# All later embedding tiles turned by DMA, longer groups of sums, and smaller weight pieces in a pairwise-interaction tower

### What does this kernel compute?

```python
e = stack([tbl_f[ids[:, f]] for f in range(40)], axis=1)      # 2048 x 40 x 64
p, q = e[:, rowidx], e[:, colidx]                             # all pairs i < j: 780
z = einsum('bie,fie,bif->bi', p, param, q)                    # 2048 x 780
h = concatenate([z, dense_ctx], axis=1)                       # 796
h = maximum(h @ W_top1 + b_top1, 0)                           # 512
h = maximum(h @ W_top2 + b_top2, 0)                           # 256
y = h @ W_top3                                                # 1
```

### What does the change do?

Every tile of index 8 or higher is turned by DMA, which adds the first four tiles of chunks 1, 2 and 3; the two row buffers become one so that those slots can be turned too, with the fields in DMA order for tiles turned by DMA and in TensorE order for the others. The first tower matrix is loaded in parts, one behind each of the next weight pieces. A group sums 12 blocks where it summed 8, with 13 product slots where there were 12. A weight piece holds 9 blocks where it held 12. The lists of places are new.

```diff
-PIECE = 12
+PIECE = 9
-PROD_SLOTS = 12
+PROD_SLOTS = 13
...
-SUMS = 2 * COLS
+SUMS = 3 * COLS
...
-Z_FIRST = [0, 7, 13, 19, 25, GROUPS]
+Z_FIRST = [0, 5, 9, 14, 18, GROUPS]
...
-TILE_AT = [-29, -22, -22, -7, -5, 3, 4, 4, 17, 22, 34, 43, 56, 64, 72, 88, 95, 111, 131, 172]
-STEP_AT = [32, 53, 88, 102, 126, 141, 165]
-TURN_LAG = 14
-GROUP_LAG = [3, 5, 3, 3, 7, 5, 4, 8, 8, 8, 7, 5, 3, 6, 3, 6, 6, 4, 4, 8, 6, 8, 6, 5, 4, 6, 5, 5, 6, 6, 3, 5, 2]
+TILE_AT = [-30, -26, -25, -15, -14, -11, -1, 11, 16, 22, 32, 43, 52, 67, 71, 79, 93, 130, 140, 143]
+STEP_AT = [36, 56, 92, 103, 138, 149, 171]
+TURN_LAG = 15
+GROUP_LAG = [8, 6, 3, 6, 3, 8, 8, 5, 3, 4, 7, 8, 5, 3, 4, 7, 7, 7, 6, 6, 5, 6]
...
 def by_dma(tile):
-    return tile % TILES >= (FIXED if tile >= TILES else FIRST_TURNED)
+    return tile >= FIRST_TURNED
...
-        rows = sb("rows", [P, 2 * FIXED, BT, 2, E])
-        ring_rows = sb("ring_rows", [P, G_SLOTS, 2, BT, E])
+        rows = sb("rows", [P, 2 * FIXED + G_SLOTS, BT * 2 * E])
...
+        def fields(tiles, slots, t):
+            if by_dma(tiles[0]):
+                return rows[:, slots, :].rearrange("p k (f t e) -> p k f t e", f=2, t=BT)[:, :, :, t, :]
+            return rows[:, slots, :].rearrange("p k (t f e) -> p k t f e", f=2, t=BT)[:, :, t, :, :]
...
                 sp.dma_start_transpose(
                     words[:, :, :].rearrange("p f (t b) -> p (f t) b", b=P),
-                    ring_rows[:, slot - 2 * FIXED, :, :, :].rearrange("p f t e -> p (f t e)").bitcast(U16),
+                    rows[:, slot, :].bitcast(U16),
                 ).then_inc(words_turned, 16)
...
                 if piece == MLP_BEHIND:
-                    for dst, src in ((b1[:, :], b1c), (b2[:, :], b2c), (w3[:, :], w3c), (w2[:, :, :], w2p),
-                                     (w1[:, :], w1z)):
+                    for dst, src in ((b1[:, :], b1c), (b2[:, :], b2c), (w3[:, :], w3c), (w2[:, :, :], w2p)):
                         sp.dma_start(dst, src).then_inc(mlp_in, 16)
+                if MLP_BEHIND < piece <= MLP_BEHIND + ZT:
+                    part = slice((piece - MLP_BEHIND - 1) * H1, (piece - MLP_BEHIND) * H1)
+                    sp.dma_start(w1[:, part], w1z[:, part]).then_inc(mlp_in, 16)
...
-                    nc.vector.tensor_tensor(dst[:, j, :, :], src[:, bank, :, :],
-                                            rows[:, fixed_slot(c):fixed_slot(c) + FIXED, t, :, :].rearrange(
-                                                "p k f e -> p k (f e)"),
+                    nc.vector.tensor_tensor(dst[:, j, :, :, :], src[:, bank, :, :, :],
+                                            fields(fixed, slice(fixed_slot(c), fixed_slot(c) + FIXED), t),
                                             ALU.mult).then_inc(t_free, 1)
```

More of the change, by code:

```diff
@@ L542, in _ @@
                         nc.gpsimd.indirect_dma_start(
-                            out=rows_of(slot, f, t), out_offset=None, in_=tables[m * 2 + f],
+                            out=fields([tile], slice(slot, slot + 1), t)[:, 0, f, :], out_offset=None, in_=tables[m * 2 + f],
                             in_offset=bass.IndirectOffsetOnAxis(ap=idx_now[:, c % 2, col:col + 1], axis=0),
@@ L633, in _ @@
                 if n == NI:
-                    act.wait_ge(mlp_in, 5 * 16)
+                    act.wait_ge(mlp_in, (4 + ZT) * 16)
                 if n in STEPS_AT:
@@ L684, in wide @@
                     wait_reduced(dve, number - WIDE_SLOTS + 1)
-                dst = wide_prod[:, number % WIDE_SLOTS, :, :].rearrange("p j (k f) -> p j k f", k=FIXED)
-                src = ring[:, :, :].rearrange("p b (k f) -> p b k f", k=FIXED)
+                dst = wide_prod[:, number % WIDE_SLOTS, :, :].rearrange("p j (k f e) -> p j k f e", k=FIXED, f=2)
+                src = ring[:, :, :].rearrange("p b (k f e) -> p b k f e", k=FIXED, f=2)
+                fixed = [c * TILES + k for k in range(FIXED)]
                 for j, bank in enumerate(BANKS["item", n]):
                     dve.wait_ge(t_ready, 2 * n + j + 1)
-                    nc.vector.tensor_tensor(dst[:, j, :, :], src[:, bank, :, :],
-                                            rows[:, fixed_slot(c):fixed_slot(c) + FIXED, t, :, :].rearrange(
-                                                "p k f e -> p k (f e)"),
+                    nc.vector.tensor_tensor(dst[:, j, :, :, :], src[:, bank, :, :, :],
+                                            fields(fixed, slice(fixed_slot(c), fixed_slot(c) + FIXED), t),
                                             ALU.mult).then_inc(t_free, 1)
@@ L771, in transpose_tile @@
                 for t in range(BT):
-                    last = nc.tensor.transpose(dst[:, P * t:P * t + P], both(slot, t), ident[:, :])
+                    last = nc.tensor.transpose(dst[:, P * t:P * t + P], rows[:, slot, 2 * E * t:2 * E * t + 2 * E], ident[:, :])
                 last.then_inc(transposed, 1)
@@ L839, in tower_step @@
                     if s == 0:
-                        pe.wait_ge(mlp_in, 5 * 16)
+                        pe.wait_ge(mlp_in, (4 + ZT) * 16)
                         pe.wait_ge(z_copied, z_all(c))
```

### What does the profiler show before the change?

How to read it: one execution, slowest core, us unless ns; L and a number is a source line. 1 busy time by engine, 2 the same in 40 slices (tenths; PEclk the granted TensorE clock), 3 DMA queues, 4 the chain that set the end, 5 groups by cost and what they waited for, 6 DMA issues and landing times.

```text
span 1227.0 us, 22841 instructions
## 1 busy us (share of the span) xinstructions
PE 1182.4 (96%) x5824; PEld 460.4 (38%) x5824; DVE 1043.7 (85%) x1704; ACT 954.7 (78%) x7177; POOL 577.6 (47%) x615
## 2 busy tenths in 40 slices
PE   6879999999959999999999999999999999999999
PEld 3223443333323333333434333333333333333333
DVE  5768999999848898889988898899999888898980
ACT  0049999786538998898949999888959999888951
POOL 4556454555555554655555555555455555400000
PEclk9988999999979999999999999999999999999999
DMA  6224643332344443324354442423244434311200
GB/s 177 85 51 116 180 108 99 73 104 74 63 112 110 117 110 99 80 65 91 80 131 115 116 108 72 105 72 86 76 102 121 108 105 106 94 59 31 60 2 0
DMA packets 115756, 112.31 MB, mean 92 GB/s; under 512 B 78972, under 2 KB 94844, under 8 KB 115496
## 3 DMA queue, kind: packets, MB, share of 16 engines
q1 hardware_dynamic: 94880, 88.65, 25.9%
q0 software_dynamic: 19456, 19.96, 8.3%
q10 hardware_dynamic: 1288, 2.24, 0.7%
HBM read 79.32 MB, written 0.01 MB: 65 GB/s over the span
## 4 chain that ended last, share of the span: by engine, by line
PE 64%; POOL 14%; DMA 12%; issue 8%; SPq 1%; ACT 0%; POOLq 0%
PE ring L798 27%; PE ring L803 14%; PE z_ps L821 13%; POOL ring_rows L542 10%; PE ring L827 8%; DMA ring_rows<-tbl,idx_now 5%; POOL rows L542 4%; DMA rows<-tbl,idx_now 4%; PE ring L831 2%; DMA words<-ring_rows 2%; DMA planes<-words 1%; SPq L483 1%; PE ring L834 1%; DMA idx_now<-idx 0%; PE ring L772 0%
## 5 line engine op out<-in xcount | busy, mean ns | idle before, releaser
L611 ACT ACTIVATE wide_prod<-wide_prod 128x64 f32<-128x64 f32 x3520 | 840.9, 242 | 52.3 <-DVE wide_prod L689 48.3
L676 DVE TENSOR_TENSOR prod<-ring,e_t 128x512 f32<-128x512 f32 x1008 | 629.0, 680 | 108.9 <-PE ring L798 108.1
L611 ACT ACTIVATION_READ_ACCUMULATOR wide_prod<-wide_prod 128x1 f32 x3520 | 664.8, 189 | 0.0
L542 POOL DMA_INDIRECT ring_rows<-tbl,idx_now x480 | 453.2, 944 | 385.7 <-DMA ring_rows<-tbl,idx_now 251.9
L798 PE MATMUL ring<-e_t,w 64*128 64x512 f32 x2176 | 558.1, 609 | 19.6 <-issue 14.0
L689 DVE TENSOR_TENSOR wide_prod<-ring,rows 128x512 f32<-128x512 f32 x512 | 327.0, 680 | 21.7 <-PE ring L803 17.9
L798 PEld LDWEIGHTS ring<-e_t,w 64*128 64x128 f32 x2176 | 217.8, 187 | 311.9 <-issue 193.6
L803 PE MATMUL ring<-w,e_t 64*128 64x512 f32 x1024 | 288.6, 611 | 5.0 <-DVE wide_prod L689 3.1
L821 PE MATMUL z_ps<-prod,strip 128*32 128x512 f32 x2096 | 253.1, 598 | 0.0
L542 POOL DMA_INDIRECT rows<-tbl,idx_now x128 | 123.6, 965 | 103.4 <-DMA rows<-tbl,idx_now 59.3
L803 PEld LDWEIGHTS ring<-w,e_t 64*128 64x128 f32 x1024 | 109.3, 188 | 143.9 <-issue 70.9
(11 more groups left out here) (25 smaller groups left out, 110.7 us busy)
## 6 DMA issues: line engine op xcount, KB each, us to landing
w<-weights SPq DMA_DIRECT2D x64, 768.0 KB
planes<-words SPq DMA_DIRECT2D x240, 64.0 KB
ring_rows<-tbl,idx_now POOLq DMA_INDIRECT x480
rows<-tbl,idx_now POOLq DMA_INDIRECT x128, 2.5
w<-weights SPq DMA_DIRECT2D x4, 512.0 KB
z_t<-tbl SPq DMA_DIRECT2D x8, 224.0 KB
w<-w1z SPq DMA_DIRECT2D x1, 1792.0 KB, 10.1
h<-hot_ids ACTq DMA_DIRECT2D x6, 256.0 KB
```

The source lines that it names most:

```text
L542: nc.gpsimd.indirect_dma_start(out=rows_of(slot, f, t), out_offset=None, in_=tables[m * 2 + f], in_offset=bass.IndirectOffsetOnAxis(ap=idx ...
L611: last = nc.scalar.activation(products, products, ACT.Copy, accum_out=z_b[:, h, t, col:col + 1])
L676: nc.vector.tensor_tensor(dst[:, j, :], ring[:, bank, :], e_t[:, k, :], ALU.mult).then_inc(t_free, 1)
```

### How fast was the old version?

| what | value |
|---|---|
| time, median of 3 runs | 1227.81 us (1227.16 to 1231.01) |
| the profiled execution's own time, and its span | 1228.75 us, 1227.0 us |
| busy TensorE, VectorE, ScalarE, GpSimd | 1182.4, 1043.7, 954.7, 577.6 us |
| chain that ended last | TensorE 64%, GpSimd 14%, DMA 12%, issue 8% |
| matmuls that sum products (L821) | 2096, 253.1 us busy |
| transposes of tiles on TensorE (L772) | 64, 10.1 us busy, 7.2 us idle before them |
| ScalarE copy of a tile turned by DMA, and by TensorE | 1165 ns, 591 ns |
| read from HBM | 79.32 MB |

### What happened to the run time?

The kernel now needs 1.8% more time.

The changed kernel takes 1253.01 us (median of 10 runs, 1247.54 to 1257.28), beside 1230.09 us for the kernel before in the same comparison (10 runs, 1227.16 to 1236.68). The ratio is 1.0178, 95% interval 1.0154 to 1.0202: slower by 22 us by the ratio and by 23 by the medians, where 1215 us was forecast. The profiled execution took 1248.94 us, with a span of 1247.0 us; it is one of the shorter of its kernel.

What follows compares the result with a forecast made beforehand. The prediction took TensorE to set the time from about 380 us; 10 us from fewer groups plus 4.8 and 1.6 from transposes made 16 us off, less 3 given back, so 1215 us, 8 times in 10 between 1203 and 1229.

Steps and rivals of the forecast that it cites:

- work taken from TensorE was counted in full: Behind about 380 us TensorE, busy 179.46 of 180 us, sets the time, so work removed there counts in full: 16 us.
- The price of a change of kind: One group of sums costs TensorE about 0.33 us beyond its work; about 31 fewer groups behind 380 us save 10 us.
- The transposes' 6.4 us: First four tiles of chunks 2 and 3: transposes leaving TensorE save 4.8 us busy and 1.6 us for 8 kind changes.
- The head of chunk 1: Removing transposes there ends TensorE's queueing behind a gather, but gathers come no sooner, so nothing was counted.
- The weight pieces: Pieces of 9 blocks give less lead than 12; with ScalarE's copies and turned tiles ahead of loads, 3 us given back.
- The way to the slower side that was named: TensorE's idle time ahead of 380 us doubles, some 10 us of weight waits follow: about 1236 us; chance of slower 0.11.

### Why was the prediction wrong?

- **The step that failed: work taken from TensorE was counted in full, and what the change does to TensorE's waits for banks was put at nothing.** The prediction read TensorE as the engine that sets the time behind 380 us, since it showed as busy for nearly every microsecond there, and summed what the change takes off it. The reading was right for the kernel before: in the inside of the last chunk, a stretch of 160 items, TensorE's own work is 225.5 of 226.8 us (an estimate from the starts of its matmuls), and it is held 1.3 us by banks of the ring that VectorE has not freed. The work did shrink, to 223.1 us. But the changed kernel holds TensorE 9.1 us in the same stretch, which went to 232.2 us. In the insides of the three later chunks together TensorE's work fell by 11 us, and its time held rose by 27 (3.2 of it a wait for a tile turned by DMA). A held matmul is recorded as busy, so the busy share that the prediction leaned on, 227.0 of 227.0 us before and 232.0 of 232.0 after, cannot show it; the records of the same 3200 item matmuls can, 847 us before and 906 after.

  The Trainium skill, in "Perfetto Trace Analysis", section "Identifying the Most-Contended Engine", says that the matmul busy share is not a good measure of how close TensorE is to roofline, and that headroom is judged by the matmul work done and by the weight loads' share. This trace agrees on the busy share. It does not bear out the weight loads' share as a measure of what was left here: that was 38% of the stretch before and 41% after, with the same number of loads (1124 and 1127) and less work.

- **The main cause: bursts of sums too long for the ring.** While TensorE sums a group, VectorE lives on banks filled earlier, about 3.07 us of work. A group of 8 blocks holds TensorE 1.85 us, a group of 12 about 2.7 us, and with the next product's own time 3.94 us pass, so VectorE stands idle 0.86 us at most groups: 16.9 us behind groups in chunk 2, where groups of 8 left 6.1, and 14.7 against 3.7 in chunk 3. From one group of 12 to the next VectorE needs 10.8 us and TensorE 10.6, so VectorE cannot make the gap up; the ring fills, and TensorE is held about as long. With the groups put back to 8 blocks, together with the places of tower steps that fit them, the kernel took 1236.0 us, 17 below the changed kernel's 1253.0; TensorE was held 1.1 us in the last chunk's inside, and the stretch took 226.6 us. Groups of 4 blocks, with the changed kernel's step places, held TensorE 1.0 us.

- **Step places and group length go together.** Groups of 8 with the changed kernel's step places took 1254.9 us: tower steps then stood 0 to 2 items from a group where 5 or 6 had been, VectorE ran dry at the steps instead, and TensorE was held 9.3 us. So the cost is of side work of TensorE that comes in one stretch, whether as one long group or as a group and a step. In the changed kernel itself the steps stood clear, and VectorE's gaps at them did not grow (19.4 us before, 18.3 after).

- **The price of a change of kind was right, and it counted.** The prediction gave 10 us for 31 fewer groups at 0.33 us each. In the last chunk's inside 8 fewer groups took 2.4 us of work off, 0.30 each; cutting each group of 12 in two put 0.32 back for each burst added; and groups of 4 cost 0.27 us for each group more than with groups of 8. The Trainium skill's "TensorEngine Tiling (Array Packing)", section "Key Properties", states that changing the tiling mode drains TensorE; the trace agrees in that the matmuls on either side of a change start about 0.1 us later. With groups of 4, 176 groups more than in the changed kernel, the time was 1252.2 us and not 58 us longer, because the time that TensorE had been held went away at the same time.

- **The transposes' 6.4 us counted too.** In the kernel before, the insides of chunks 1 and 2 have 2.0 us more of TensorE's work than that of chunk 3, for three of four tile transposes. With the groups and steps of before put back, these stretches took 227.5 and 226.5 us, 1.3 and 1.8 less than before. With pieces of 12 as well, the kernel took 1228.8 us beside 1233.0 us for the kernel before, ratio 0.9982 (0.9958 to 1.0006): what was won there and at the start of chunk 1 was lost again at tiles turned by DMA that came late in chunk 1 (waits of TensorE of 5.8 and 2.3 us).

- **The head of chunk 1 was misread.** The prediction had TensorE queue behind a gather there until the transposes go, and counted nothing for it. The kernel before has a wait of 14.0 us there, and it ended when a weight piece landed that SyncE's queue had kept behind a tile being turned. It is 5.1 us in the changed kernel's trace, and VectorE reached item 20 of chunk 1 7 us sooner. In the other traces with the changed tile places and pieces of 9 it is 8.6 to 13.2 us, so part of this gain may be luck of the traced execution.

- **The weight pieces were seen but priced too low.** The prediction set 3 us for ScalarE's copies, the turned tiles ahead of the weight loads and the smaller pieces together. In the changed kernel TensorE waits 3.5 and 2.5 us for weights at the heads of chunks 2 and 3, and those heads took 5.6 and 3.8 us more. With groups and steps already back, going from pieces of 9 to 12 (and 13 product slots to 12) took the time from 1236.0 to 1228.8 us, 7 us; the two heads became 20 us shorter in the trace, and a stall in chunk 1 gave 10 of them back. ScalarE's longer copies, 7 us more busy, never showed as a cost inside chunks 2 and 3. The way to the slower side that was named, TensorE's idle time doubled ahead of 380 us and some 10 us of weight waits behind it, gave 1236 us. The weight waits came, 6.0 us, but TensorE's idle time ahead of 380 us fell from 40.0 to 32.1 us, and the larger part of the loss was not in it.

By the measured medians the loss of 23 us splits into 17 us for the groups with their step places and 7 us for the pieces with their slots; by the ratios, each to the kernel before timed beside it, into 18 and 6. The rest is within the measurement. Two things stay open: whether other places would have served groups of 12 better, since the changed kernel has the only set that was tried with it, and how much of the 7 is the piece and how much the slots. The two came together in the change: three pieces of 9 free 4,608 bytes of a partition, and the 13th slot takes 4,096.

### What carries over to other kernels?

A producer that runs ahead of its consumer through a ring of buffers looks 100% busy whether it works or waits for buffers. Take the start-to-start time of its instructions where nothing holds them, add that up for a stretch, and compare: what is left over is time held. Do it before taking work off, for the busy engine of two may have no time to spare and still gain nothing. Where both engines need nearly the same time, as here, every stop of one that the ring cannot cover is lost for both. Any side work of the producer must fit, in one stretch and with the time of the next product, into what the filled ring holds; shorter pieces of side work fit better and cost more changes of kind. Group sizes and the places of other side work belong together: move one and the other no longer fits.

### What did the runs show that I had not expected?

- Half-height matmuls that run side by side when banks are free (four take 1.02 us) take 1.72 us when each waits for its bank, with no idle time in the record.
- Groups of 4, 8 and 12 blocks with the changed kernel's other places all took the same time, 1252.2, 1254.9 and 1253.0 us, and not for the same reason: in the inside of the last chunk TensorE was held 1.0, 9.3 and 9.1 us, and its own work was 232.6, 225.5 and 223.1 us. Moving seven tower steps and the turns by a few items took 19 us off the middle one.
- Smaller weight pieces cost only where a load stands behind turned tiles in the one queue, at the heads of chunks (5.66 us of waiting at one place). Inside chunks 2 and 3 they cost nothing that shows: 226.5 and 226.6 us, as against 228.3 and 226.8 before.
